# The orthogonal factor by 64 Gauss steps on the Gram matrix beside the top rows, one triangular correction, and angles of the upper triangle only

**Profile.** How to read it: one execution, slowest core, us unless ns; L and a number is a source line. 1 busy time by engine, 2 the same in 40 slices (tenths; PEclk the granted TensorE clock), 3 DMA queues, 4 the chain that set the end, 5 groups by cost and what they waited for, 6 DMA issues and landing times. The chain is left out here.

```text
span 1793.9 us, 27045 instructions
## 1 busy us (share of the span) xinstructions
PE 1580.6 (88%) x8672; PEld 1063.4 (59%) x8672; DVE 1017.8 (57%) x2775; ACT 764.5 (43%) x1436; POOL 525.1 (29%) x608
## 2 busy tenths in 40 slices
PE   6978997589999989989999999753999999999996
PEld 3377974334444435444443534343999999999986
DVE  4577754377777767787777777341333434333432
ACT  1111111227655545555556565502444444444442
POOL 1141002231423262443526250642131312121221
PEclk9999999679999989999999999856999999999998
DMA  3451000343333354736436352538777777878675
GB/s 95 96 149 57 1 1 1 88 132 124 111 121 105 122 189 115 245 103 203 155 118 216 101 208 59 179 138 339 267 254 259 247 257 248 264 242 268 233 246 173
DMA packets 159724, 292.73 MB, mean 163 GB/s; under 512 B 31629, under 2 KB 136557, under 8 KB 152310
## 3 DMA queue, kind: packets, MB, share of 16 engines
q1 hardware_dynamic: 139294, 238.58, 40.2%
q0 software_dynamic: 20320, 52.80, 9.8%
HBM read 196.04 MB, written 94.88 MB: 162 GB/s over the span
## 5 line engine op out<-in xcount | busy, mean ns | idle before, releaser
L1358 DVE TENSOR_REDUCE mx<-ringR 128x1 f32<-128x512 f32 x512 | 343.1, 682 | 88.2 <-PE ringR L1957 86.3
L1023 ACT ACTIVATE PT<-ringS 128x512 f32<-128x512 f32 x512 | 295.2, 596 | 189.6 <-PE ringS L1969 159.4
L1694 DVE TENSOR_TENSOR Gl<-GF,Gh 128x512 fp32r<-128x512 f32 (+1 forms) x171 | 110.6, 649 | 280.5 <-ACT Gh L1148 280.2
L1957 PE MATMUL ringR<-Ks,Qs 108*128 108x512 bf16 x512 | 210.7, 413 | 51.5 <-DVE mx L1358 37.3
L1905 PE MATMUL ringS<-xn,wt 128*128 128x512 f32 (+1 forms) x1026 | 247.7, 377 | 1.4 <-DVE xn L1685 1.4
L886 POOL DMA_INDIRECT out_y<-et,xg x70 | 118.3, 1689 | 442.4 <-DVE et L1712 414.7
L1143 ACT ACTIVATE GF<-ringS,b1s 128x512 f32<-128x512 f32 (+1 forms) x171 | 112.0, 655 | 291.9 <-PE ringS L1907 290.2
L1969 PE MATMUL ringS<-Qs,Ks 111*128 111x512 bf16 x512 | 201.4, 399 | 2.7 <-ACT PT L1023 2.7
L1905 PEld LDWEIGHTS ringS<-xn,wt 128*128 128x128 f32 x1026 | 179.4, 190 | 30.0 <-DVE xn L1685 1.8
L1957 PEld LDWEIGHTS ringR<-Ks,Qs 108*128 108x128 bf16 x512 | 55.4, 109 | 186.6 <-DVE mx L1358 116.8
L1983 PE MATMUL bankO<-PT,Va 128*32 128x512 f32 x1024 | 156.3, 658 | 2.0 <-ACT PT L1023 1.2
(11 more groups left out here) (402 smaller groups left out, 2910.7 us busy)
## 6 DMA issues: line engine op xcount, KB each, us to landing
wt<-split_scratch SPq DMA_DIRECT2D x57, 1824.0 KB, 11.7
split_scratch<-rec SPq DMA_DIRECT2D x36, 608.0 KB, 4.9
Qs<-qk_scratch SPq DMA_DIRECT2D x192, 72.0 KB
qk_scratch<-prt SPq DMA_DIRECT2D x96, 126.0 KB
xr<-slot_scratch SPq DMA_DIRECT2D x16, 704.0 KB, 5.3
xg<-slot_scratch SPq DMA_DIRECT2D x16, 592.0 KB, 3.9
Ks<-qk_scratch SPq DMA_DIRECT2D x32, 216.0 KB
raw<-in_w SPq DMA_DIRECT2D x36, 144.0 KB
```

What stands on the lines that cost most here:

```text
L1023: act.activation(PT[:, h % 2, kt, :], shifted_bank(4 * h + kt), ACT.Exp, scale=SCALE)\
L1358: v.tensor_reduce(mx[:, q, s, t:t + 1], R[t % 2][:], AX.X, ALU.max, negate=True).then_inc(S["smax"], 1)
L1957: mm(r, Qs[0:KROWS, h, t * 128:(t + 1) * 128], Ks[0:KROWS, h, :], start=True, stop=True)\
```

**Timings so far.**

- median of three runs: 1793.56 us (1791.78 to 1799.98)
- profiled execution, its own time: 1795.64 us
- its span: 1793.9 us
- TensorE (PE) busy: 1580.6 us, 88% of the span
- VectorE (DVE) busy: 1017.8 us, 57%
- ScalarE (ACT) busy: 764.5 us, 43%
- GpSimd (POOL) busy: 525.1 us, 29%
- PE busy, 0 to 40 us: 25.13 of 40 us
- PE busy, 40 to 100 us: 57.20 of 60 us
- PE busy, 100 to 200 us: 82.88 of 100 us
- PE busy, 200 to 260 us: 59.79 of 60 us
- PE busy, 280 to 300 us: 9.79 of 20 us
- granted TensorE clock, each stretch to 300 us: 1.00

**Reference program.**

```python
v = silu(cond) @ W.T + b                 # cond 8 x 288, W 2016 x 288
A[:, iu, ju] = v; A[:, ju, iu] = -v      # 8 x 64 x 64, upper triangle and its negative
R = expm(A)
U, _ = jnp.linalg.qr(P)                  # P 288 x 64
z = einsum('btn,nd->btd', x, U)          # x 8 x 512 x 288
x_rot = x + einsum('btd,nd->btn', einsum('btd,bde->bte', z, R) - z, U)
```

**Patch.** The loop works on X, 128 rows by 128 columns: above the top 64 rows of P beside zeros, below the Gram matrix of P beside the identity. In each of 64 steps four broadcast products read a window of 65 columns of it, and one update on 128 partitions writes it. The right half is the inverse that the steps accumulate. Behind the loop a first factor is formed with it, its Gram matrix gives one triangular correction, and U and its transpose come from two further products. The Gram matrix and the transpose of P are formed ahead of the loop. The angle blocks keep only the columns from the diagonal block on: block n has 8 rows of 64 - 8n columns, where it had 512 in all. The first angle piece comes in step 2, all steps of the exponential and the squarings come one step later, and GpSimd builds more constants and fills the angle tile with zeros. Where lines are left out the rest is moved numbers and renamed banks.

```diff
-    return 3 + piece * 2 // 3
+    return 2 + piece * 2 // 3
+
+
+NVF = 8
+VROW = D // NVF
...
-SQ0 = 31
+SQ0 = 32
...
+        def vf_cols(n):
+
+            return VROW * (D - VROW * n)
+
+        def angles(ap, n):
+
+            return ap.rearrange('p (r c) -> p r c', r=VROW)[:, :, VROW * n:D]
...
+            sp.dma_start(X[0:D, 0:D], P[0:D, :]).then_inc(S["ld_P"], 16)
...
-            link(pool.memset(maskge[:], 1.0))
-            link(pool.affine_select(out=maskge[:], in_=maskge[:], compare_op=ALU.is_ge, fill=0.0, base=0,
-                                    pattern=[[-1, D]], channel_multiplier=1))
-            link(pool.memset(striu[:], 1.0))
-            link(pool.affine_select(out=striu[:], in_=striu[:], compare_op=ALU.is_gt, fill=0.0, base=0,
-                                    pattern=[[1, D]], channel_multiplier=-1))
+            link(pool.memset(below[:], -0.25))
+            link(pool.affine_select(out=below[:], in_=below[:], compare_op=ALU.is_gt, fill=0.0, base=0,
+                                    pattern=[[-1, 2 * D]], channel_multiplier=1))
+            link(pool.tensor_copy(mneg[0:D], below[0:D, 0:D]))
+            link(pool.tensor_copy(mneg[D:128], below[D:128, D:128]))
+            link(pool.tensor_scalar(twice[:], ident[0:D, 0:D], 2.0, None, ALU.mult))
+            link(pool.tensor_scalar(halved[:], ident[0:D, 0:D], 0.5, None, ALU.mult))
+            link(pool.tensor_scalar(i15[:], ident[0:D, 0:D], 1.5, None, ALU.mult))
+            link(pool.memset(X[0:D, D:2 * D], 0.0))
+            link(pool.tensor_copy(X[D:128, D:2 * D], ident[D:128, D:128]))
+            link(pool.memset(vf[:], 0.0))
...
+            link(pool.tensor_tensor(wtri[:], ltri[0:D, 0:D], halved[:], ALU.add))
...
-                        act.activation(vf[:, n * 512:(n + 1) * 512], bank[2 + n % 2][0:NB, :], ACT.Copy).then_inc(S["vf_ready"], 1)
+                        act.activation(angles(vf[:, n * 512:(n + 1) * 512], n), bank[2 + n % 2][0:NB, 0:vf_cols(n)]
+                                       .rearrange("p (r c) -> p r c", r=VROW), ACT.Copy).then_inc(S["vf_ready"], 1)
...
+            act.wait_ge(S["at_ps"], 1)
+            act.activation(AT[:], bank[4][0:D, 0:C], ACT.Copy).then_inc(S["at_sb"], 1)
             for j in range(D):
+                act.wait_ge(S["qrG"], j + 1)
+                act.activation(sc[:, 4:5], bank[7][:, 0:1], ACT.Sqrt).then_inc(S["sigma"], 1)
                 act.wait_ge(S["qrD"], j + 1)
-                act.activation(sc[:, 0:1], R[0][0:CH, j:j + 1], ACT.Sqrt).then_inc(S["sigma"], 1)
+                act.activation(Ms[:], R[0][:, j:j + D + 1], ACT.Copy).then_inc(S["m_sb"], 1)
                 side(j)
-                if j + 1 < D:
-
-                    act.wait_ge(S["upd"], 3 * j + 1)
-                    act.activation(a0m[:, (j + 1) % 2:(j + 1) % 2 + 1], A[:, 0, j + 1:j + 2], ACT.Identity,
-                                   scale=maskge[:, j + 1:j + 2]).then_inc(S["a0"], 1)
-            act.wait_ge(S["expm_ps"], PS_VT)
-            act.activation(VT[:], bank[2][0:D, 0:C], ACT.Copy).then_inc(S["expm_act"], 1)
-            act.wait_ge(S["expm_ps"], PS_XT)
-            act.activation(XX[:, 1, :], bank[3][0:D, 0:D], ACT.Copy).then_inc(S["XT_ready"], 1)
-            for k in range(5):
-                act.wait_ge(S["p_X"], k + 1)
-                act.activation(XX[:], bank[4][0:D, 0:2 * D].rearrange("p (k j) -> p k j", k=2), ACT.Copy)\
-                    .then_inc(S["XT_ready"], 1)
-                if k < NCH:
-                    act.wait_ge(S["xT_ps"], k + 1)
-                    act.activation(xT[:, k, :], XB[k][0:CH, :], ACT.Copy).then_inc(S["xT_sb"], 1)
+
+            def first_x(c):
+                act.wait_ge(S["xT_ps"], c + 1)
+                act.activation(xT[:, c, :], XB[c][0:CH, :], ACT.Copy).then_inc(S["xT_sb"], 1)
+
+            first_x(0)
+            act.wait_ge(S["p_U"], 3)
+            act.activation(QT[:], bank[7][0:D, 0:C], ACT.Copy).then_inc(S["UT_ready"], 1)
+            first_x(1)
+            first_x(2)
+            act.wait_ge(S["p_U"], 6)
+            act.activation(UT[:], bank[7][0:D, 0:C], ACT.Copy).then_inc(S["UT_ready"], 1)
...
-            v.wait_ge(S["ld_P"], 32)
-            v.tensor_tensor(a0m[:, 0:1], A[:, 0, 0:1], maskge[:, 0:1], ALU.mult).then_inc(S["a0"], 1)
-            sig, g2, nb, w, al, rc = (sc[:, k:k + 1] for k in range(6))
+            v.memset(R[0][D:128, 0:2 * D], 0.0).then_inc(S["at_sb"], 1)
+            v.memset(bank[6][D:128, 0:1], 0.0).then_inc(S["at_sb"], 1)
+            v.wait_ge(S["at_ps"], 2)
+            v.tensor_copy(X[D:128, 0:D], bank[5][D:128, 0:D]).then_inc(S["upd"], 1)
+            sgn, w, rc, coef, sig = (sc[:, k:k + 1] for k in range(5))
+            x0 = bank[6][:, 0:1]
             for j in range(D):
-                am = a0m[:, j % 2:j % 2 + 1]
+                nb = nbs[:, j:j + 1]
 
                 def signal(ins):
                     chain[0] += 1
                     ins.then_inc(S["dch"], 1)
 
+                v.wait_ge(S["qrX"], j + 1)
+                link(v.tensor_scalar(sgn, x0, 0.0, 0.5, ALU.is_ge, ALU.subtract))
+                v.wait_ge(S["sigma"], j + 1)
+                link(v.tensor_tensor(nb, sig, sgn, ALU.mult))
+                signal(v.scalar_tensor_tensor(w, x0, nb, nb, ALU.add, ALU.mult))
+                v.wait_ge(S["m_sb"], j + 1)
                 v.wait_ge(S["qrE"], j + 1)
-                link(v.tensor_copy(Es[:, j:D], R[1][0:CH, j:D]))
-                link(v.tensor_scalar(g2, Es[:, j:j + 1], 0.0, 2.0, ALU.is_ge, ALU.mult))
-                signal(v.scalar_tensor_tensor(al, g2, -1.0, Es[:, j:j + 1], ALU.add, ALU.mult))
-                v.wait_ge(S["sigma"], j + 1)
-                v.wait_ge(S["dch"], chain[0])
-                signal(v.scalar_tensor_tensor(nb, g2, -1.0, sig, ALU.add, ALU.mult))
-                link(v.scalar_tensor_tensor(w, al, sig, R[0][0:CH, j:j + 1], ALU.mult, ALU.add))
-                signal(v.reciprocal(rc, w))
-                if j + 1 < D:
-                    signal(v.scalar_tensor_tensor(t1[:, j + 1:D], Es[:, j + 1:D], nb, R[0][0:CH, j + 1:D],
-                                                  ALU.mult, ALU.add))
-                if j + 1 < D:
-                    v.wait_ge(S["dch"], chain[0])
-                    signal(v.tensor_scalar(cc[:, j + 1:D], t1[:, j + 1:D], rc, -1.0, ALU.mult, ALU.mult))
-                v.wait_ge(S["a0"], j + 1)
-                link(v.scalar_tensor_tensor(V0[:, j:j + 1], ident[0:CH, j:j + 1], nb, am, ALU.mult, ALU.add))
-                if j + 1 < D:
-                    for t in range(NCH):
-                        vj = V0[:, j:j + 1] if t == 0 else A[:, t, j:j + 1]
-                        v.scalar_tensor_tensor(A[:, t, j + 1:D], cc[:, j + 1:D], vj, A[:, t, j + 1:D],
-                                               ALU.mult, ALU.add).then_inc(S["upd"], 1)
+                signal(v.scalar_tensor_tensor(rowt[:], Ms[:, 1:D + 1], nb, R[1][:, j + 1:j + D + 1], ALU.mult, ALU.add))
+                v.wait_ge(S["dch"], chain[0] - 1)
+                link(v.reciprocal(rc, w))
+                link(v.scalar_tensor_tensor(coef, X[:, j:j + 1], rc, mneg[:, j:j + 1], ALU.mult, ALU.mult))
+                v.scalar_tensor_tensor(X[:, j + 1:j + D + 1], rowt[:], coef, X[:, j + 1:j + D + 1],
+                                       ALU.mult, ALU.add).then_inc(S["upd"], 1)
                 side(j)
                 if SQ0 < j < SQ0 + 2 * NSQ and (j - SQ0) % 2:
                     square((j - SQ0) // 2)
             v.wait_ge(S["dch"], chain[0])
-            v.tensor_copy(A[:, 0, :], V0[:]).then_inc(S["V_ready"], 1)
-
-            v.wait_ge(S["expm_ps"], PS_S)
-            link(v.tensor_tensor_reduce(out=Y[:], in0=R[0][0:D, 0:D], in1=ident[0:D, 0:D], scale=1.0, scalar=0.0,
-                                        op0=ALU.mult, op1=ALU.add, accum_out=dd[:, 0:1]))
-            link(v.reciprocal(dd[:, 1:2], dd[:, 0:1]))
-            link(v.tensor_scalar(dd[:, 2:3], dd[:, 1:2], -2.0, None, ALU.mult))
-            link(v.tensor_scalar(dd[:, 3:4], dd[:, 1:2], 2.0, None, ALU.mult))
-            v.scalar_tensor_tensor(XX[:, 0, :], R[0][0:D, 0:D], dd[:, 2:3], striu[:], ALU.mult, ALU.mult)\
-                .then_inc(S["expm_dve"], 1)
-            v.wait_ge(S["expm_act"], VT_DONE)
-            v.tensor_scalar(Y[:], VT[:, 0:D], dd[:, 3:4], None, ALU.mult).then_inc(S["Y_ready"], 1)
-            for k in range(6):
-                v.wait_ge(S["p_Y"], k + 1)
-                v.tensor_tensor(Y[:], Y[:], bank[5][0:D, 0:D], ALU.add).then_inc(S["Y_ready"], 1)
+            link(v.reciprocal(rnb[:], nbs[0:D, :]))
+            v.wait_ge(S["p_U"], 1)
+            v.scalar_tensor_tensor(ZT[:], bank[6][0:D, 0:D], -0.5, rnb[:], ALU.mult, ALU.mult).then_inc(S["U_ready"], 1)
             v.wait_ge(S["p_U"], 2)
-            pu = bank[6][0:CH, 0:NCH * D].rearrange("p (t d) -> p t d", t=NCH)
-            v.tensor_scalar(U[:, 1:NCH, :], pu[:, 1:NCH, :], -1.0, None, ALU.mult).then_inc(S["U_ready"], 1)
```

(165 more changed lines are left out.)

**After the run.** Faster: a run takes 0.63% less time than it did.

The changed kernel took 1782.51 us, the median of six runs (1774.95 to 1787.14), against 1793.9 us for the kernel before (1788.43 to 1799.98): a ratio of 0.9937, with an interval of 0.9916 to 0.9957. It is faster by 0.6%, 11 us, where 24 us were forecast. The profiled execution took 1784.51 us with a span of 1782.6 us.

A forecast was written before the change was run, and what follows sets the result against it. TensorE was taken to mostly set the pace of the 64 steps, with all after about 300 us unchanged; angles -20, squarings +2, modulation and exponential -2, bare steps -2, start +8, tail -10 summed to -24: 1769 us, range 1757 to 1782.

The forecast's parts named there:

- strongest way to a worse time: 128-wide weights cost 0.5 us more a step over 44 steps bound by TensorE, start grows by 12: about 1796 us.
- Squarings: The 32 steps with squarings beside them: new products cost TensorE 1.44 us against 1.38 before, no gain, +2 us.
- Modulation and exponential: Steps with modulation and exponential beside them: a gain from the few that wait for VectorE, -2 us.
- Angles: Steps with angle pieces: columns fall from 4096 to 2304, saving 18.8 us, plus a wait gone, less a 2.6 us floor: -20.
- Bare steps: Three steps with nothing beside them, which wait for the chain through ScalarE and VectorE: -2 us.
- Start: Ahead of the loop: fill of 4096 elements, more masks, transposes, Gram product and copies add 8 us.
- Tail: After the loop: the 6.26 us copy of V goes and six rounds of the inverse become one correction, -10 us.

**Why the prediction was wrong.**

It forecast 1769 us (1757 to 1782) by a saving of 24 us in the part ahead of the first rotation. The direction was right; the saving was 11, and the median, 1782.51 us, lies just outside the range.

**The main cause: changes of weight shape on TensorE.** The prediction put the four new products of a step at 1.44 us, 0.24 for each instruction with weights 128 wide and 0.12 for each 64 wide. They took 1.74 us. It priced each product as if it stood among its like. In the changed kernel a 128-wide product, two 64-wide ones, another 128-wide one and then the 64 x 64 squarings follow each other, four changes of shape a step where the old step had two, and the weight load after a change doesn't start ahead of its product, as it does between products of one shape (by 0.07 us). With the two 128-wide products moved together, and nothing else, the products took 1.53 us and the step 3.38 instead of 3.64, the first rotation started 8.6 us earlier and the kernel took 1768.31 us (0.9855 of before; the changed kernel 0.9937). That time is close to the forecast, but by a coincidence of terms, as the next points show. The prediction's own strongest way to a worse time was this term, the 128-wide weights costing 0.5 us a step more; they cost 0.3. The Trainium skill says in "TensorEngine Tiling (Array Packing)", Key Properties, that changing the tiling mode, not just the tile, drains TensorE, and under Available Configurations it lists 64 x 128 and 64 x 64 as configurations of their own. The traces agree with that as far as they go: 0.13 us came back for each of two changes taken away. That the engine drains is not shown by them.

**Squarings, forecast +2, measured +9.2.** That TensorE sets these steps was right. The new products were put at 1.44 us and took 1.74; the old ones were put at 1.38, and took 1.46 by the starts, since the 1.97 us that the prediction took off for a squaring is its length and reaches 0.08 us over the start of what follows. So a step grew by 0.28 us and not by 0.06, in 32 steps: they are 3.64 us long with TensorE never idle, where 3.35 stood before. That VectorE has less to do brought nothing here. Without the product that only feeds the root, 31 of these steps took 112.84 us instead of 128.97.

**Modulation and exponential, forecast -2, measured +1.5.** The 12 steps from 19 to 30 gained 1.4 us (67.02 to 65.58), near the forecast. The rest is one step more in this stretch, 2.9 us, since everything of the exponential was put a step later; in exchange the tail has one step less.

**Angles, forecast -20, measured -14.0.** The price of a piece was right: it fell with its columns, from 3.58 to 0.59 us for two. But 18.8 us off the product gave only 14.4: with all columns again these steps took 70.63 us instead of 56.25, and the kernel 1794.02 us, 0.9993 of before. Set by TensorE alone, and by an estimate from these prices, the 16 steps would have taken 16 x 1.74 us for their products and 24.2 for the shortened pieces, 52.0 us; they took 4.2 more, in steps on the floor of the new chain. With the last blocks TensorE idles 0.57 us a step for VectorE's update, and 1.48 in the last of them. The floor is 2.9 us a step, not the 2.6 estimated: the four products with their changes of shape stand in the chain, which waits for the second window product, the last of the four.

**Bare steps, forecast -2, measured -0.7.** They take 2.9 us instead of 3.2 to 3.5 for the same reason, and one of the three took 3.40, with VectorE's operations stretched beside GpSimd's (0.52 and 0.72 us instead of 0.16 and 0.22).

**Start, forecast +8, measured +8.0.** TensorE is released at 15.23 us instead of 9.15, 3.50 of it the fill of the angle tile, and the loop begins 1.9 us later still.

**Tail, forecast -10, measured -15.2.** The mechanism was right; 3.6 of the 15.2 us are the last of the 64 steps, which stood here before and among the squarings after, and 11.6 are left against the 10 forecast. The copy of V had stood 6.26 us beside GpSimd's fill of 6.92. With that copy alone rewritten as a maximum in the kernel before, it took 0.22 us, but the next 64-column operation with one SBUF tensor stood 3.98 us and only 4.1 us came through (1788.94 us). In the changed kernel no operation of a kind that waited there runs beside the fill, so all of it goes. From the first products behind the copy to the first product with U the kernel before took 14.6 us (289.71 to 304.30), 7.0 of them the six rounds of the inverse; in the changed kernel the first factor and its one correction take 7.5 (286.24 to 293.70). The Trainium skill, "SBUF — State Buffer", Practical consequences, says that copy and tensor_scalar can enter a mode with two ports, in which VectorE and GpSimd block each other for a whole instruction, the first to issue holding the shared pair, and that an operation with two SBUF inputs contends only with a GpSimd operation that reads. The traces agree: GpSimd only wrote, the 64-column copy and tensor_scalar stood, and the two-input maximum didn't. Not every tensor_scalar stood: those of one column took 0.15 us beside the fill.

So the whole gain of 11 us is that of the shorter angle product, the fill that it needs ahead of the loop included. Start, steps and tail of the new factorisation cancel each other: +8.0 and about +10 against -15.2, and with all angle columns its first rotation started 3.4 us later than before.

**What to carry to other kernels.**

Price a small TensorE product with its neighbours: where steps are paced by the engine, read the start-to-start distance across each change of weight shape, and put products of one shape next to each other before counting instructions. Shifting work off VectorE gives nothing in a step where TensorE has no idle rows; there a better order helps (1768.31 us), or a product less, and one whose single column another product already delivers is the first to go (1746.85 us without it). A stall beside a GpSimd fill can move to a later operation when one victim is rewritten, so look at all that run in the fill's time. And when a share of steps moves from one stretch to another, compare step by step before judging a term.

**What was unexpected of the hardware.**

With 64-wide weights, 64 more moving columns cost nothing (0.62 us for two products with 1 and 65 columns, and with 65 and 65), but in a product followed by weights of another shape they cost 0.10 us (0.51 to 0.61). And the removal of one product of 0.51 us shortened a step's products by 0.64 us (1.74 to 1.10), because its changes of shape went with it. Whether the width of the weights or the partitions that they lie in (64 to 127 for the 128-wide ones, 0 to 63 for the others) makes the change was not separated by a run. One place in TensorE's timeline of the changed kernel speaks for the width, a 64-wide product (L1848) with weights in partitions 64 to 127, issued behind the last squaring (L1824), whose weights lie in 0 to 63:

```profile
283.18 0.36 PE L1848 MATMUL bankO<-ident,X 64*64 64x64 f32 x1
283.29 0.31 PE L1824 MATMUL ringS<-RT,RR 64*64 64x64 f32 x1
283.35 0.31 PE L1848 MATMUL bankO<-ident,X 64*64 64x64 f32 x1
283.39 0.42 PE L1824 MATMUL ringS<-RT,RR 64*64 64x64 f32 x2
```

Its two instructions stand between those of the squaring, which keep their distance of about 0.11 us: products of one shape in other partitions ran side by side, with no gap for the change.
